# Expert layers: a gelu buffer with eight places in place of two

## The diff under test

`hg` gets a place for each of the eight chunks. Gelu of chunk c goes to place c, and waits until VectorE has split the chunk that had the place before, which is that of the expert before (n - KF) and no longer the one two chunks back (n - 2).

```diff
-        hg = mem.sb("hg", [P, 2, CAP], F32)
+        hg = mem.sb("hg", [P, KF, CAP], F32)
...
                 for c in range(KF):
                     n = KF * e + c
                     act.wait_ge(s["m1"], n + 1)
-                    wait(act, s["h_split"], n - 1)
-                    nc.scalar.activation(hg[:, c % 2, :], hp[c % HRING][:, 0:CAP], ACT.Gelu).then_inc(s["gelu"], 1)
+                    wait(act, s["h_split"], n - KF + 1)
+                    nc.scalar.activation(hg[:, c, :], hp[c % HRING][:, 0:CAP], ACT.Gelu).then_inc(s["gelu"], 1)
...
-                    own.link(nc.vector.tensor_copy(h_h[:, c, :], hg[:, c % 2, :]))
-                    nc.vector.tensor_tensor(h_l[:, c, :], hg[:, c % 2, :], f32(h_h[:, c, :]),
+                    own.link(nc.vector.tensor_copy(h_h[:, c, :], hg[:, c, :]))
+                    nc.vector.tensor_tensor(h_l[:, c, :], hg[:, c, :], f32(h_h[:, c, :]),
                                             ALU.subtract).then_inc(s["h_split"], 1)
```

## The program it belongs to

```python
# E = 8 experts, C = 320 places each, H = 256, I = 1024
dispatch_data = jnp.einsum('tec,th->ech', sec_mask_f, tokens)
h = jnp.einsum('ech,ehi->eci', dispatch_data, wi)
h = jax.nn.gelu(h, approximate=False)
expert_out = jnp.einsum('eci,eih->ech', h, wo)
ans = jnp.einsum('tec,ech->th', combine_weights, expert_out)
```

## Where the time went without the edit

| | |
|---|---|
| median of three runs | 1590.35 us |
| the profiled execution | 1589.71 us, span 1588.0 us, granted clock 0.931 |
| TensorE busy, whole span | 1364.4 us (86%) |
| VectorE busy | 938.3 us (59%) |
| ScalarE busy | 688.2 us (43%) |
| gelu, 128 times | 56.1 us; ScalarE idle before it 165.5 us, of that until the first product 99.6 and until VectorE's split 65.9 |
| TensorE busy, 841 to 858 us (an expert of the second layer) | 17.00 of 17.00 us, granted clock 1.00 |
| TensorE busy, 909 to 926 us | 8.03 of 17.00 us, granted clock 0.78 |
| second product, matmuls at full clock | started 0.12 us apart |

### Profiler output for the unedited kernel

The page is one execution under the profiler, slowest core; times in us unless marked ns, Lnnn a source line. Parts: engine busy times, 40 slices in busy tenths (PEclk is TensorE's granted clock), DMA queues, the critical chain, the costliest instruction groups (busy, mean ns, idle before and its releaser), DMA issues. The chain is left out here.

```text
span 1588.0 us, 23534 instructions
## 1 busy us (share of the span) xinstructions
PE 1364.4 (86%) x8284; PEld 1048.6 (66%) x8284; DVE 938.3 (59%) x1817; ACT 688.2 (43%) x1547; POOL 679.4 (43%) x583
## 2 busy tenths in 40 slices
PE   5799747998998998888569947978999999999898
PEld 5799732443443443347569946757899989999777
DVE  6445477666656656655495666745655555555465
ACT  2344323544443444441325413436555555555453
POOL 5555353764763764443635616444211111111153
PEclk9999956999998999996689977989999999999999
DMA  7444120000000000003435212012000000000101
GB/s 268 147 151 146 48 70 0 1 1 1 1 0 1 1 1 1 1 1 126 151 103 176 98 34 100 1 53 67 14 1 1 1 0 0 0 1 1 64 14 41
DMA packets 51266, 74.98 MB, mean 47 GB/s; under 512 B 4033, under 2 KB 42081, under 8 KB 51169
## 3 DMA queue, kind: packets, MB, share of 16 engines
q1 hardware_dynamic: 48096, 65.30, 12.5%
q0 software_dynamic: 3072, 8.39, 1.6%
HBM read 57.17 MB, written 16.52 MB: 46 GB/s over the span
## 5 line engine op out<-in xcount | busy, mean ns | idle before, releaser
L919 DVE TENSOR_REDUCE gqa_M<-gqa_A_ps 128x2 f32<-128x1024 f32 x126 | 153.9, 1221 | 165.9 <-PE gqa_A_ps L1069 165.5
L818 POOL TENSOR_TENSOR gqa_PS<-gqa_PT 128x512 f32<-128x512 f32 x128 | 160.7, 1277 | 187.5 <-ACT gqa_PT L877 184.5
L877 ACT ACTIVATE gqa_PT<-gqa_S_ps 128x512 f32<-128x512 f32 x256 | 141.3, 597 | 157.4 <-PE gqa_S_ps L1079 155.9
L1314 POOL TENSOR_TENSOR win_E<-win_E,win_inverse 128x512 f32<-128x512 f32 x64 | 66.7, 1042 | 294.7 <-DVE win_inverse L1437 294.7
L1090 PE MATMUL gqa_V_ps<-gqa_PT,gqa_V 128*64 128x512 f32 x512 | 132.9, 642 | 14.5 <-ACT gqa_PT L877 14.0
L1352 ACT ACTIVATE win_E<-win_S_ps,win_negmax 128x128 f32<-128x128 f32 x256 | 90.6, 366 | 118.8 <-DVE win_negmax L1433 118.8
L277 POOL TENSOR_TENSOR moe_wi_l<-moe_wi_raw,moe_wi_h 128x2048 fp32r<-128x2048 f32 x16 | 73.8, 4612 | 135.1 <-ACT moe_wi_h L308 135.0
L322 ACT ACTIVATE moe_hg<-moe_bank 128x320 f32<-128x320 f32 x128 | 56.1, 438 | 165.5 <-PE moe_bank L516 99.6
L527 PE MATMUL moe_bank<-moe_wo_h,moe_h_h 128*128 128x256 f32 x384 | 110.1, 287 | 0.0
L527 PE MATMUL moe_bank<-moe_wo_h,moe_h_l 128*128 128x256 f32 x384 | 108.6, 283 | 0.0
L527 PE MATMUL moe_bank<-moe_wo_l,moe_h_h 128*128 128x256 f32 x384 | 108.6, 283 | 0.0
(11 more groups left out here) (290 smaller groups left out, 3975.6 us busy)
## 6 DMA issues: line engine op xcount, KB each, us to landing
moe_wi_raw<-in_L_ffn_wi SPq DMA_DIRECT2D x16, 1024.0 KB, 5.0
moe_wo_raw<-in_L_ffn_wo SPq DMA_DIRECT2D x16, 1024.0 KB, 8.0
moe_xg<-slots SPq DMA_DIRECT2D x16, 256.0 KB, 7.6
expert_rows<-moe_ys SPq DMA_DIRECT2D x16, 256.0 KB, 2.2
slots<-moe_h_l SPq DMA_DIRECT2D x5, 512.0 KB, 9.6
all_X<-in_L_attn_x SPq DMA_DIRECT2D x4, 512.0 KB, 6.4
win_raw<-in_L_attn_Wo SPq DMA_DIRECT2D x8, 256.0 KB, 3.1
win_raw<-in_L_attn_Wq SPq DMA_DIRECT2D x6, 256.0 KB, 2.7
```

The source lines that it names most:

```text
L818: nc.gpsimd.tensor_tensor(PS[:, i, f, :], PT[:, f, 2 * i, :], PT[:, f, 2 * i + 1, :], ALU.add).then_inc(s["add"], 1)
L877: nc.scalar.activation(PT[:, f, k, :], S_ps[:, n % SRING, :], ACT.Exp, scale=SCALE).then_inc(s["ex"], 1)
L919: nc.vector.tensor_reduce(M[:, j, p, :], first_scores(g, j)[:, 0:2, 0:L], AX.X, ALU.max).then_inc(s["mx"], 1)
L1314: nc.gpsimd.tensor_tensor(E[:, t % 2, :, :], E[:, t % 2, :, :], inverse[:, t % 2, :].unsqueeze(2).to_broadcast([P, BLK * PAIRS, KEYS]), AL ...
```

## A guess before measuring

TensorE sets the pace where fed; at the second layer's large holes VectorE's chain (rounding, `ys` copies, first split, second product) remains. Third expert 6, last 3, steady experts 2.7 sum to 11.7 us: 1578.6 us, between 1573.5 and 1584.

## Measured

Run time went down by 0.54%.

| | before | after |
|---|---|---|
| median of five runs each | 1590.35 us (1586.98 to 1591.53) | 1579.88 us (1573.55 to 1584.34) |
| ratio after to before, 95% interval | | 0.9946 [0.9924, 0.9968] |
| profiled execution, its span | 1589.71, 1588.0 us | 1582.93, 1581.2 us |
| first expert layer, first `ys` copies to last | 118.97 us | 116.87 us |
| second expert layer, the same | 139.45 us | 136.17 us |

The kernel became faster. The four stretches are differences of starts in the timelines of the two traces. They show that the expert layers themselves gave 2.10 + 3.28 = 5.4 us between those marks. The stretch between the two layers was 1.8 us shorter in this pair of traces.

A forecast was written before the change was run, and what follows sets the result against it.

The forecast's parts named there:

- Steady experts: Steady experts: a 1.90 us cast delays gelu 2 and TensorE stands 0.24 us; over eleven experts 2.7 us to gain.
- Last expert: Last expert of the second layer: second product starts 925.0, ends 935.7 against 938.66 us, a 3 us gain.
- slow clock: Second product after a TensorE hole: 2 us added to its 8.6 us, as a pair takes 0.90 us, not 0.45.
- Third expert: Third expert, second layer: second product starts at 827.5, ends at 838 instead of 844.00 us, 6 us gained.
- idle moments: VectorE in the expert before the third: its own idle time, about 1.3 us, goes too.
- move the delay, not to add to it: GpSimd's 4.6 us split starts earlier and can fall on VectorE's splits instead of the rounding, with no added delay.
- The strongest way to a slower kernel: GpSimd's split falls on VectorE's splits in every steady expert, adding 1 us to each of 14: 1602 us; slower 0.03.

## Afterwards

### Why the prediction was right in its time and wrong in one of its terms

**The cause of the measured gain.** With two places, gelu of a chunk waited for VectorE's split two chunks back, and TensorE's first product waited for gelu to free a bank. In every expert that made a small hole on TensorE, and three large ones, 22.2 us together, where VectorE was busy with the rounding. After the change none of the three is left; with the rounding left out and two places kept they were gone too. With the old wait put back and the eight places kept, the kernel took 0.9993 [0.9976, 1.0011] of the time before, so the wait is the cause. Between marks in the traces, the starts of VectorE's `ys` copies that close each expert, the change gains 2.10 us in the first expert layer and 3.28 us in the second, 5.4 us in all, the same to 0.02 us in two traces of it. A second timing of 12 runs against 29 gave 0.9963 [0.9943, 0.9983], 5.9 us.

**Steady experts: right.** The prediction held that a cast of 1.90 us delays the gelu of chunk 2 and with it TensorE by 0.24 us, 2.7 us over eleven experts. Measured: 2.10 us over the seven steps of the first layer and 0.85 us over the four steps of the second from expert 2 to expert 6 (79.23 us before, 78.38 after), 2.95 us in all; nine of the eleven steps gained 0.22 to 0.33 us, the first of the first layer 0.52 and that of expert 6 0.11. With eight places in the second layer alone, the first layer kept its 118.96 us.

**Last expert: right.** It was to end 3 us earlier, as its second product can start with the first split after the rounding, with 2 us added for a slow clock. Measured from the copies of expert 6 to those of expert 7: 15.43 us before, 12.78 after, 2.65 us. TensorE waited 6.02 us for the split, the next 19 matmuls started 0.21 us apart in place of 0.12, at a granted clock of 0.50 from 921 to 925 us, and from the start of the second product to the copies it took 10.79 us where 10.7 was forecast.

**Third expert: wrong, and the largest term.** It was to bring 6 us, as its second product could start right behind the rounding. The start came as forecast: counted from the first copies of the layer it lies at 28.44 us, where the forecast of 827.5 us is 28.3 (827.5 - 799.21). The end did not. From the copies of expert 0 to those of expert 2 the kernel took 44.79 us before and 45.01 after: nothing. The step to expert 1 gained 1.81 us, mostly as VectorE lost its idle moments there (1.3 us was forecast), and the step to expert 2 gave back 2.03. The step that failed is the one on GpSimd, which starts earlier and can fall on VectorE's splits: "I expect that to move the delay, not to add to it". That held in the second expert, where GpSimd's two operations of 4.6 us moved from the rounding to the splits and the rounding became shorter by as much. In the third expert VectorE has no rounding for them to move from. There they used to run after the last split, because the third gelu waited 10.74 us for the first split, the first product waited for that gelu, and ScalarE reached the next weights only behind both; once ScalarE ran ahead, GpSimd's operations began 7.3 us earlier against the first copies of the layer (826.77 - 795.58 = 31.2 us after them in place of 837.71 - 799.21 = 38.5) and held a cast for 4.73 and a subtraction for 4.66 us in place of 0.32 and 0.49. TensorE stood 5.80 us with three quarters of its second product done. With the change kept and GpSimd made to wait for the last split of each expert, it held up none of the splits there, and the same stretch took 37.89 us: 6.9 us less than before the change, near the 6 us that the prediction had given.

A smaller step missed too. The prediction put a hole ahead of the second product of the third expert and 2 us for the slow clock after it. In the changed kernel the hole came earlier, 6.66 us in the second product of the second expert, under the first collision, and the third expert's second product began at full clock, its matmuls 0.12 us apart. Only with GpSimd made to wait did the hole lie where it was forecast, 7.11 us long.

The strongest way to a slower kernel that the prediction named, such a collision in every steady expert, did not come about: in the changed kernel with the rounding left out, TensorE waited for no split and the steps from one expert to the next took 16.8 to 17.0 us, the last 15.68. (The price of 1602 us put on it does not add up: 14 us more is 1592.6 us from the forecast and 1604.4 us from the time before.) In a steady expert VectorE is not late: in the first layer after the change the last split ended at 95.8 us and GpSimd started at 97.28.

Of this collision the Trainium skill, in "SBUF — State Buffer", section "Who interferes with whom", says that a VectorE cast in its two-port mode, or an operation with two SBUF inputs, and a GpSimd operation that reads SBUF exclude each other, and that the later one blocks in full. The traces agree: the cast was held 4.70 - 0.32 = 4.4 us and the subtraction 4.67 - 0.49 = 4.2 us, nearly one whole GpSimd operation each, and GpSimd had started first both times (800.27 and 804.86 us against 800.39 and 805.12). That this cast runs in its two-port mode is shown by no run here.

**The sum.** 6 + 3 + 2.7 = 11.7 us gave 1578.6 us, and 1579.88 was measured. With the third expert at what the traces show, 0.2 us lost, the sum is 5.5 us, which gives 1585 us, just outside the stated range of 1573.5 to 1584. The median came out nearer to the forecast than these terms allow because the rest of the kernel scatters: five runs of the changed kernel lay between 1573.55 and 1584.34 us. The second timing puts the gain at 5.9 us, with 2.7 to 9.0 by its interval, and leaves the forecast of 11.7 us outside. The direction was rightly foreseen; that the median came within 1.3 us of the forecast is chance, and so, in part, is that the range held.

### What to carry to other kernels

A deeper buffer takes a wait off an engine, and with it an order that nobody wrote down: look at what that engine starts next, and which engines that sets off earlier. Where two engines hold each other up, place the long operation of one where the other has nothing urgent, by a wait if need be; here, between the marks in the traces, the wait that was taken away brought 5.4 us and the one that was put in another 6.9 us. Judge a change of a few us by the distance between marks around it in the traces, as total times of some runs scatter by more than that.

### What the runs showed of the hardware

- A GpSimd subtraction of 4.6 us (128x2048) holds not only VectorE subtractions but also casts (4.70 in place of 0.32 us) and operations with a constant (on int32 data 4.37 in place of 0.55 us, on fp32 data 4.89 in place of 0.56). VectorE's copy out of PSUM was not held: the three copies to `ys` at 844.00 us in the kernel before took 1.09 us in the middle of such an operation (842.28 us, 4.64 long), and 1.08 us elsewhere. Two such GpSimd operations in a row let one VectorE operation through between them, so a chain of short operations loses twice: 4.4 + 4.2 us here.
- After waits of 5.8 and 6.7 us TensorE went on at the 1.2 GHz level: matmuls 0.21 us apart in place of 0.12, with a granted clock of 0.50 from 836.6 to 839.9 us and from 809.9 to 815.7 us.
- The kernel before took between 1577.38 and 1593.16 us in 29 runs on one chip, 16 us, while the first expert layer took 118.92 to 119.00 us in the four traces that have its old form and 116.87 us in the four of the new. The scatter lies in the other stages: over six traces in which their work is the same, the stretch between the two expert layers took 603.17 to 612.53 us and the one behind the second layer 644.27 to 652.23 us. What sets it was not tried.
